# TensorE's order within a step: turning blocks of probabilities ahead of making scores

### Which function is being tuned?

```python
qkv = x @ W_attn + b_attn                       # 16 heads, width 8
att = einsum('bhqd,bhkd->bhqk', q, k) / sqrt(8)
probs = softmax(where(causal, att, -inf))
fire = sigmoid(softplus(steepness) * (probs - 0.1 * abs(threshold)))
mod = probs * (fire + sigmoid(leak) * (1 - fire))
mod = mod / (sum(mod) + 1e-8)
x = layernorm(x + (mod @ v) @ W_proj + b_proj)
h = x @ W_in + b_in
route = top 2 of softmax(h @ W_gate + b_gate), renormalised
moe = sum over experts of route * (relu(h @ W1 + b1) @ W2 + b2)
out = layernorm(x + moe @ W_out + b_out)
```

### What was edited?

In TensorE's list, the turns of a step are issued ahead of the scores of that step. They also stand ahead of the test `step < 0`, which makes no difference to them, since no chunk is due before step 7.

```diff
             for step in range(SCORES_LAG, END):
+                for c in range(CHUNKS):
+                    n, r = divmod(step - T_LAG - T_AT[c], NT)
+                    if r == 0 and 0 <= n < HEADS:
+                        transposes(n, c)
                 n, sub = divmod(step - SCORES_LAG, NT)
                 for i in STEP_TILES[sub] if n < HEADS else []:
                     scores(n, i)
                 if step < 0:
                     continue
-                for c in range(CHUNKS):
-                    n, r = divmod(step - T_LAG - T_AT[c], NT)
-                    if r == 0 and 0 <= n < HEADS:
-                        transposes(n, c)
                 for gr in range(NG):
```

### What does the profiler show before the change?

One profiled execution on the slowest core, in us unless ns is written; L12 is line 12 of the kernel. 1 busy time (PEld: TensorE's weight loads), 2 busy tenths in 40 slices (PEclk: granted clock), 3 DMA queues, 4 the chain that ended last, 5 costly groups with the idle time before them and its releaser, 6 DMA issues.

```text
span 940.0 us, 18688 instructions
## 1 busy us (share of the span) xinstructions
PE 702.2 (75%) x5663; PEld 532.8 (57%) x5729; DVE 679.0 (72%) x1894; ACT 622.7 (66%) x1631; POOL 575.2 (61%) x787
## 2 busy tenths in 40 slices
PE   2578688776766699877997879679887786894960
PEld 1355455444444567655775657556674665894960
DVE  3387867787978578888886788788889874654441
ACT  3499968996688688877886878568887772200100
POOL 5357646765698565646966777548965784155213
PEclk7699998998799799999998998889999998997875
DMA  3822201111321225432543355233553336897931
GB/s 92 257 78 65 61 21 49 51 29 36 99 86 43 70 81 169 122 96 77 160 152 119 111 163 156 75 109 98 172 157 101 106 120 217 253 338 227 290 132 42
DMA packets 95447, 114.79 MB, mean 122 GB/s; under 512 B 11075, under 2 KB 62838, under 8 KB 95350
## 3 DMA queue, kind: packets, MB, share of 16 engines
q1 hardware_dynamic: 88086, 103.65, 36.6%
q0 software_dynamic: 4096, 8.40, 2.8%
q10 hardware_dynamic: 3168, 1.57, 0.6%
HBM read 89.39 MB, written 24.71 MB: 121 GB/s over the span
## 4 chain that ended last, share of the span: by engine, by line
PE 27%; DVE 21%; POOL 16%; ACT 13%; issue 12%; DMA 7%; SPq 3%; ACTq 0%; POOLq 0%; DVEq 0%
POOL ering L644 7%; PE misc L1197 6%; PE tbank L1182 6%; ACT ering L823 6%; DVE modt L908 5%; DVE nmax L967 4%; ACT tring L777 3%; POOL w2f L717 3%; POOL slot_in L707 3%; DMA w2f<-slot_out,sidx 3%; PE sbank L1263 2%; PE misc L1235 2%; PE misc L1249 2%; PE misc L1218 2%; DMA slot_out<-yb 1%
## 5 line engine op out<-in xcount | busy, mean ns | idle before, releaser
L644 POOL TENSOR_TENSOR ering<-ering,rden 128x512 f32<-128x512 f32 (+3 forms) x512 | 355.9, 721 | 209.5 <-DVE rden L895 207.4
L777 ACT ACTIVATE tring<-tbank,hb,hs 128x512 f32<-128x512 f32 (+1 forms) x384 | 271.2, 714 | 97.9 <-PE tbank L1182 91.2
L823 ACT ACTIVATE ering<-sbank,nmax 128x512 f32<-128x512 f32 (+3 forms) x512 | 266.8, 535 | 62.7 <-DVE nmax L967 61.6
L1182 PE MATMUL tbank<-ident,ering 128*128 128x128 f32 x1280 | 223.3, 292 | 62.5 <-DVE modt L908 43.1
L967 DVE TENSOR_REDUCE nmax<-sbank 128x1 f32<-128x512 f32 (+3 forms) x512 | 236.4, 485 | 31.3 <-PE sbank L1265 29.9
L908 DVE SCALAR_TENSOR_TENSOR modt<-tring,ha,tbank 128x512 f32<-128x512 f32 (+1 forms) x384 | 248.8, 650 | 4.2 <-DMA slot_in<-modt 2.5
L1182 PEld LDWEIGHTS tbank<-ident,ering 128*128 128x128 f32 x1280 | 144.4, 150 | 94.5 <-DVE modt L908 39.4
L1263 PE MATMUL sbank<-kstack,qstack 128*128 128x128 bf16 (+3 forms) x446 | 122.5, 306 | 57.6 <-ACT ering L823 39.8
L1263 PEld LDWEIGHTS sbank<-kstack,qstack 128*128 128x128 bf16 x512 | 52.7, 103 | 128.7 <-ACT ering L823 80.1
L1265 PE MATMUL sbank<-causal,identb 128*128 128x128 bf16 x512 | 103.2, 228 | 18.5 <-ACT ering L823 13.5
L823 ACT ACTIVATION_READ_ACCUMULATOR ering<-sbank,nmax 128x1 f32 x512 | 109.4, 214 | 0.0
(11 more groups left out here) (170 smaller groups left out, 874.4 us busy)
## 6 DMA issues: line engine op xcount, KB each, us to landing
wt<-w_folded SPq DMA_DIRECT2D x77, 320.0 KB, 4.0
wt<-L_ffn_W_pack SPq DMA_DIRECT2D x77, 258.0 KB, 3.1
ering<-w_folded SPq DMA_DIRECT2D x22, 320.0 KB, 5.3
qstack<-q_scratch SPq DMA_DIRECT2D x192, 32.0 KB
ering<-L_ffn_W_pack SPq DMA_DIRECT2D x22, 258.0 KB, 4.2
xg<-slot_in SPq DMA_DIRECT2D x21, 256.0 KB, 3.8
slot_out<-yb SPq DMA_DIRECT2D x21, 256.0 KB, 4.6
q_scratch<-qpart SPq DMA_DIRECT2D x24, 128.0 KB
```

The costliest lines, as they stand in the source:

```text
L644: g.tensor_tensor(e, e, rden[:, n % ERING, i:i + 1].to_broadcast([P, w]), ALU.mult).then_inc(s_prob, 1)
L777: a.activation(tring[:, m % TRING, 0:w], tbank[:, c, 0:w], ACT.Tanh, bias=hb[:, n % H:n % H + 1], scale=hs[:, n % H:n % H + 1]).then_inc(s ...
L823: a.activation(ering[:, n % ERING, P_OFF[q]:P_OFF[q] + w], sbank[:, Q_BANK[i], Q_COL[i]:Q_COL[i] + w], ACT.Exp, bias=nmax[:, n % ERING, i: ...
L1182: last = t.transpose(tbank[:, c, P * j:P * (j + 1)], ering[:, n % ERING, P_OFF[q] + P * k:P_OFF[q] + P * (k + 1)], ident[:, :])
```

### What were the times without the change?

| | us |
|---|---|
| median of 3 runs | 944.09 (943.73 to 953.23) |
| the profiled execution, its own time | 941.75 |
| its span | 940.0 |
| TensorE matmuls busy | 702.2 |
| VectorE busy | 679.0 |
| ScalarE busy | 622.7 |
| GpSimd busy | 575.2 |

### Faster or slower?

The kernel needs nearly the same time, 0.38% more.

| | before | after |
|---|---|---|
| median of 20 runs each, us | 945.05 (940.87 to 953.23) | 949.27 (944.24 to 952.47) |
| the profiled execution, its own time, us | 941.75 | 951.84 |
| its span, us | 940.0 | 950.1 |
| its mean granted clock, share of full | 0.908 | 0.916 |

The ratio is 1.0038, with a 95% interval of 1.0021 to 1.0054: slower by 0.4%, well within 1%. (The ratios in this document are not quotients of the two medians, which would be 1.0045 here, so the two can differ by some tenths of a per cent.) The two profiled executions lie 10 us apart and the medians only 4.2 us, so the profiles show where waits went, and the medians what they cost.

A forecast was written before the change was run, and what follows sets the result against it. No attention engine was taken as full; in-order queues waiting for each other set the pace. 15 us gained from ScalarE's idle time less 5 us for held scores gave about 10 us less: 934 us, 914 to 960 in 8 of 10.

The forecast's parts named there:

- No instruction is added, the turns start earlier, the scores later: TensorE's attention steps: turns about 0.5 us earlier per step, scores 0.6 us later by a block of four turns.
- At most 45 us of ScalarE's idle time can go, a third of it, 15 us, reaches the end: ScalarE's tanh waiting for turned probabilities (79.9 us, 91 times): at most 91 x 0.5 = 45 us saved, 15 us reaching the end.
- The later scores have more slack, two steps against one: Attention pipeline: maxima are due two steps after their scores, tanh one step after its turn, so later scores have more slack.
- Turns waiting at the head of the queue hold the scores, 5 us: TensorE's queue: turns waiting for VectorE (33.3 us) and GpSimd (18.4 us) now hold the scores; 5 us charged.
- Much worse if half of the 51.7 us reaches the end, 955 us: Held scores starve VectorE's maxima, then ScalarE's exponentials: 26 us lost against 15 gained; slower by over 1% had chance 0.31.
- The part after 780 us stays: The kernel after 780 us has neither turns nor scores, so its time was to stay unchanged.

### Why was the prediction wrong, and what sets the time?

The main cause: TensorE runs its matmuls in the order written, and the turns of chunk 0 wait for VectorE's modulation of the head before. (Chunk 0 is the first four of a head's ten blocks; its turns share a step with the scores of tiles 1 and 2, of 384 and 128 keys.) Put ahead of these scores, the turns make them wait too, where before the scores went out while the modulation was still under way, and the scores then stand behind the turns' own work as well. From the release of its bank to the start of tile 1's scores it took 0.48 us on average before and 1.33 after; TensorE's idle time in it rose from 0.06 to 0.41 us and its turning of blocks from 0.08 to 0.40. VectorE's idle time for the scores of this tile rose from 1.7 to 16.1 us. The whole change cost 0.38% (0.21 to 0.54), the turns of chunk 0 alone ahead of the scores 0.64% (0.44 to 0.83). By the Trainium skill, "PSUM — Partial Sum Buffer", section "Engine vs sequencer instructions", matmuls start and complete in program order while weight loads may overlap running ones; the trace agrees, the scores beginning only at 222.5 us, after four turns that had waited 1.29 us, though their bank was free from 220.85 us.

That holding costs time without any matmul out of its place is shown: taking the wait for the modulation alone ahead of the scores made the kernel slower by 0.81% (0.49 to 1.12), and the same wait instruction on a condition long met cost 0.1% (-0.18 to 0.38). How the loss of the change divides between the wait and the turns' own work is not shown. The kernel with only the waits moved delays the turns too: they started within 0.25 us of their last input in 34% of the heads before, in 17% with this wait moved, and in none with the wait for GpSimd's product moved as well. In that last kernel, slower by 0.88% (0.59 to 1.17), ScalarE's wait for turns was 90.4 us against 79.9, and its wait for maxima did not rise. No run measured the turns' work without the wait.

Point by point:

- "No instruction is added, the turns start earlier, the scores later": right. For chunk 0 the median time from the end of the modulation that it needs to the turn's start fell from 1.37 to 0.45 us. The price, 0.5 us for a pair of score matmuls that is overtaken, missed that chunk 0 overtakes two tiles and came 0.92 us earlier. The scores, priced at 0.6 us later for the turns' work, came 0.85 us later in tile 1: 0.32 for that work and 0.35 for waiting, the rest for other work.
- "At most 45 us of ScalarE's idle time can go, a third of it, 15 us, reaches the end": this is the step that failed. ScalarE's wait for turned blocks fell by 9.7 us only (79.9 to 70.2), and its wait for maxima rose by 10.8 (50.6 to 61.4), so that nothing was left. The third that was to reach the end had no source in a row. The earlier tanh was not used either: VectorE's list has the modulation two steps behind its tanh, and VectorE began the modulation of chunk 0 a median of 1.77 us after its tanh before and 2.14 us after the change. An idle time in front of the tanh was read as a gain, though what consumes the tanh was seldom waiting for it: the modulation began within 0.25 us of its end in 9% of the heads. The gain was mis-sized, then: 15 us were booked, and the time rose by 4.2.
- "The later scores have more slack, two steps against one": counted in steps, this was true, in time it was not. For tile 1 TensorE sent the scores off at once when the bank was free in 58% of the heads, and the gap to its maximum was 1.36 us in the median. After the change the gap was 0.87 us, and VectorE's wait for scores went from 16.9 to 32.0 us. With the scores moved to the end of the step it was 69.0 us and the kernel took 1.73% longer. The tile matters: with chunks 1 and 2 alone moved the wait was 29.4 us, nearly all before other tiles than this one, and no loss was shown.
- "Turns waiting at the head of the queue hold the scores, 5 us": the mechanism was right and belongs to the main cause, but it was set against a gain that did not show. That its 5 us are near the 4.2 us by which the medians differ may be luck, since they were charged without a source. TensorE's waits for modulation went from 33.3 to 79.3 us and those of the scores for exponentials from 44.2 to 4.1: one kind of wait was traded for another, and the sum of the waits of turns and scores, GpSimd's products included, rose from 95.9 to 107.8 us.
- "Much worse if half of the 51.7 us reaches the end, 955 us": its way was the right one and its size too large, 4.2 us slower instead of 11. The chunks differ: with chunk 0 alone moved the kernel took 0.64% longer (0.44 to 0.83), with chunks 1 and 2 alone 0.16% (-0.10 to 0.42).
- "The part after 780 us stays": nothing of it was touched. It took 158.9 us in the profiled execution after and 156.3 before, and 158.2 to 161.1 in the nine other kernels, which did not touch it either.

Later turns do cost: with the turns put at the end of the step, scores first, the kernel took 3.56% longer. Late turns use up the gap before the modulation (a median of 0.84 us there) and then hold VectorE: the modulation began within 0.25 us of its tanh's end in 29% of the heads. Early turns made the gap wider and the kernel no faster. No other order of TensorE's list that was tried is shown faster than the one before.

What stays open: how the loss divides between the turns' waiting and their work; whether the earlier turns gave a part back; why the whole change costs less than its chunk 0 alone (1.0038 against 1.0064, intervals that overlap); and how much of the loss an earlier modulation would give back: with chunk 0's modulation moved ahead of a maximum, putting the turns of chunk 0 ahead of the scores cost 0.45% in place of 0.64%, which the spread of the runs doesn't set apart.

### What carries over to other kernels?

When two tasks on an in-order engine change places, compare what each waits for before what each costs: the one whose input comes later, put first, lends its wait to the other. Before an idle time is booked as a gain, look at the consumer of what would come earlier: if it starts well after its input is ready, expect little from that side, and ask which wait the engine itself would meet next. Slack counted in pipeline steps is not slack in time; take it from the starts and ends of producer and consumer in the trace.

### What did the runs show of the hardware?

- A wait on TensorE for a condition that had long been met, once per head for 126 heads, made no measurable difference (ratio 1.001, 0.9982 to 1.0038).
- Single executions of one kernel differ by where the clock falls. The same stretch of heads 118 to 120 had a mean granted clock of 0.84 in one and 0.67 in the other, made up of stretches at 2.4 and at 1.2 GHz, and the two executions parted there by 3.6 us (2.98 us apart at the second chunk of head 118, 6.57 at the third of head 119) of the 10 us between their spans; TensorE had been busy for 4.5 and 3.7 us of the ten before. Over the whole span the clock was higher in the slower kernel (0.916 against 0.908), so it does not explain the result.
